# The fourth butterfly level of a Walsh-Hadamard transform, done by TensorE in PSUM

### What is the reference?

```python
def fwht(x):
    n = x.shape[-1]                      # 2048
    x = x.reshape(-1, n)
    h = 1
    while h < n:
        x = x.reshape(-1, n // (2 * h), 2, h)
        a, b = (x[..., 0, :], x[..., 1, :])
        x = jnp.stack([a + b, a - b], axis=-2).reshape(-1, n)
        h *= 2
    return x * (1 / np.sqrt(n))

gate = bitlinear(x, w_gate)
up = bitlinear(x, w_up)
intermediate = jax.nn.silu(gate) * up
return einsum('bsh,oh->bso', act_quant(fwht(intermediate)), weight_quant(w_down))
...
x = x + jnp.tanh(g_ffn[0]) * ffn(layernorm(x))
```

### Which lines change?

The fourth level pairs the slabs 2p and 2p + 1 of the third level's result `fb`. It is no longer computed into `fa`. TensorE multiplies slab 2p by [H | H] and slab 2p + 1 by [H | -H], 256 columns each, and the two are summed in PSUM, so that the sum and the difference come out side by side. The matrix `had` grows to [H | H | -H] (128 x 384) and moves into a buffer shared with earlier stages, so it is loaded once the state-space block is done. The fourth-level work of VectorE and GpSimd is gone, and the load of the last weight waits for the last matmuls of the transform instead.

```diff
-        had = sb("had", [P, P])
+        had = f32(0, 3 * P, of=shared)
...
-        LATER_LOADS = [(ident16[:], "ident16"), (had[:], "had"), (join[:], "join")]
+        LATER_LOADS = [(ident16[:], "ident16"), (join[:], "join")]
...
             sp.wait_ge(x_ssm, TQ)
+            sp.dma_start(had, d["had"]).then_inc(later_loaded, 16)
             load(w_q, "w_q", wq_loaded)
...
                 if q == NQ // 2:
-                    sp.wait_ge(fly4s, TQ + 1)
+                    sp.wait_ge(v_ready, 2 * TQ)
                     load_piece(FIN, 0)
...
-            pe.wait_ge(later_loaded, 16 * len(LATER_LOADS))
+            pe.wait_ge(later_loaded, 16 * (len(LATER_LOADS) + 1))
...
             def hadamard(t):
 
-                for odd, step_done in enumerate((fly4, fly4s)):
-                    pe.wait_ge(step_done, t + 1 if step_done is fly4 or t == 0 else TQ + 1)
-                    for o in range(odd, OT, 2):
-                        last = mm(ps[:, 4 * t + o // 4, (o % 4) * P:(o % 4 + 1) * P], fa[:, o, t * P:(t + 1) * P], had[:], start=True, stop=True)
-                        if o % (OT // 2) == OT // 2 - 1:
-                            last.then_inc(v_ready, 1)
+                pe.wait_ge(fly3, 2 * (t + 1))
+                pe.wait_ge(fly3s, t + 1)
+                for pair in range(OT // 2):
+                    for odd in range(2):
+                        last = mm(ps[:, 4 * t + pair // 2, (pair % 2) * 2 * P:(pair % 2 + 1) * 2 * P], fb[:, 2 * pair + odd, t * P:(t + 1) * P],
+                                  had[:, odd * P:(odd + 2) * P], start=odd == 0, stop=odd == 1)
+                    if pair % (OT // 4) == OT // 4 - 1:
+                        last.then_inc(v_ready, 1)
...
-            def fly_fourth(t):
-
-                s = tokens(t)
-                dve.wait_ge(fly3, 2 * (t + 1))
-                dve.wait_ge(fly3s, t + 1)
-                tt(fa[:, 0::2, s], fb[:, 0::2, s], fb[:, 1::2, s], ALU.add).then_inc(fly4, 1)
-                if t:
-                    tt(fa[:, 1::4, s], fb[:, 0::4, s], fb[:, 1::4, s], ALU.subtract).then_inc(fly4s, 1)
...
-                         4: ((fly_group, 0),), 5: ((fly_third, 0, 1), (fly_second, 1, 0)), 6: ((fly_fourth, 0), (fly_second, 1, 1)),
-                         7: ((fly_group, 1), (fly_third, 1, 0), (fly_second, 1, 2), (fly_third, 1, 1), (fly_fourth, 1))}
+                         4: ((fly_group, 0),), 5: ((fly_third, 0, 1), (fly_second, 1, 0)), 6: ((fly_second, 1, 1),),
+                         7: ((fly_group, 1), (fly_third, 1, 0), (fly_second, 1, 2), (fly_third, 1, 1))}
...
                     fly_begin(t, i)
-                    if t and i == 1:
-
-                        s = slice(0, P)
-                        pool.wait_ge(fly3, 2)
-                        g_tt(fa[:, 1::2, s], fb[:, 0::2, s], fb[:, 1::2, s], ALU.subtract).then_inc(fly4s, 1)
...
-            pool.wait_ge(fly3, 2 * TQ)
-            pool.wait_ge(fly3s, TQ)
-            g_tt(fa[:, 3::4, s], fb[:, 2::4, s], fb[:, 3::4, s], ALU.subtract).then_inc(fly4s, 1)
...
-        "had": had.astype(np.float32), "join": join,
+        "had": np.concatenate([had, had, -had], 1).astype(np.float32), "join": join,
```

More of the change, by code:

```diff
@@ L271, in gated_layers @@
             xn_ready xq_ready xqT_ps xqT_ready adq_ready sbc_ready srep_ps srep_ready gate_ps up_ps gate_scaled silu_done
-            inter_done fly1 fly2 fly2s fly3 fly3s fly4 fly4s v_ready vmul_ready q1_ready vq_ready vqT_ps vqT_ready down_ps x_ffn
+            inter_done fly1 fly2 fly2s fly3 fly3s v_ready vmul_ready q1_ready vq_ready vqT_ps vqT_ready down_ps x_ffn
             vx_ones kproj vproj vcopy k_roped k_added k_moved k_hi k_rest k_mid k_lo q_roped q_added q_moved q_hi q_rest q_mid q_lo
@@ L284, in gated_layers @@
          xn_ready, xq_ready, xqT_ps, xqT_ready, adq_ready, sbc_ready, srep_ps, srep_ready, gate_ps, up_ps, gate_scaled, silu_done,
-         inter_done, fly1, fly2, fly2s, fly3, fly3s, fly4, fly4s, v_ready, vmul_ready, q1_ready, vq_ready, vqT_ps, vqT_ready, down_ps, x_ffn,
+         inter_done, fly1, fly2, fly2s, fly3, fly3s, v_ready, vmul_ready, q1_ready, vq_ready, vqT_ps, vqT_ready, down_ps, x_ffn,
          vx_ones, kproj, vproj, vcopy, k_roped, k_added, k_moved, k_hi, k_rest, k_mid, k_lo, q_roped, q_added, q_moved, q_hi, q_rest,
```

### What did one profiled run look like?

How to read it: one execution, slowest core, us unless ns; L and a number is a source line. 1 busy time by engine, 2 the same in 40 slices (tenths; PEclk the granted TensorE clock), 3 DMA queues, 4 the chain that set the end, 5 groups by cost and what they waited for, 6 DMA issues and landing times.

```text
span 335.5 us, 4603 instructions; the slowest of 8 cores (332.6 to 335.5 us)
## 1 busy us (share of the span) xinstructions
PE 255.5 (76%) x1630; PEld 137.8 (41%) x1630; DVE 262.0 (78%) x432; ACT 197.8 (59%) x304; POOL 139.5 (42%) x109
## 2 busy tenths in 40 slices
PE   5997535297555873839869946498887999999995
PEld 2442224244242442513429916453431444445441
DVE  0698789989899889997589899944569788875575
ACT  1685868897677999867593210272351477676411
POOL 0017673579765997665311976201041111111010
PEclk9789958589969898787998996969996799999999
DMA  7999586002997912200053430473322220000001
GB/s 176 312 334 313 153 153 196 0 0 61 236 210 206 270 24 67 60 1 0 2 156 63 74 63 1 145 124 49 123 43 50 52 49 1 4 1 15 3 2 63
DMA packets 14075, 32.32 MB, mean 96 GB/s; under 512 B 2946, under 2 KB 3938, under 8 KB 13026
## 3 DMA queue, kind: packets, MB, share of 16 engines
q1 hardware_dynamic: 13476, 31.92, 37.2%
q0 software_dynamic: 576, 0.10, 0.2%
HBM read 26.57 MB, written 0.56 MB: 81 GB/s over the span
## 4 chain that ended last, share of the span: by engine, by line
PE 42%; DVE 27%; issue 10%; POOL 9%; ACT 8%; DMA 2%; DVEq 0%; POOLq 0%; SPq 0%
PE ps L670 6%; PE ps L704 5%; PE ps L650 4%; PE ps L401 4%; POOL work L1435 3%; POOL rows_values L1442 3%; DVE shared L1142 3%; PE ps L418 3%; PE ps L397 3%; PE ps L477 2%; DVE work L1320 2%; PE ps L596 2%; DMA shared<-in_w_in 2%; ACT work L829 2%; DVE work L1085 2%
## 5 line engine op out<-in xcount | busy, mean ns | idle before, releaser
L1320 DVE TENSOR_REDUCE work<-ps 128x1 f32<-128x512 f32 x64 | 41.6, 685 | 10.3 <-PE ps L650 10.1
L1442 POOL TENSOR_TENSOR rows_values<-shared,down 128x1024 f32<-128x1024 f32 x15 | 38.2, 2550 | 24.7 <-DVE shared L1142 24.7
L1142 DVE TENSOR_TENSOR_SCAN shared<-ps,rows_values,work 128x256 f32<-128x256 f32 x64 | 45.6, 736 | 2.9 <-POOL work L1435 1.6
L954 ACT ACTIVATE work<-ps 128x1024 f32<-128x1024 f32 x32 | 32.7, 1023 | 19.4 <-PE ps L704 19.0
L457 PE MATMUL ps<-work,rows_t 128*32 128x128 f32 x256 | 12.5, 323 | 36.8 <-DVE work L1085 36.8
L1435 POOL TENSOR_TENSOR work<-work,down 128x1024 f32<-128x1024 f32 x16 | 39.8, 2491 | 1.2 <-DVE work L1075 1.2
L841 ACT ACTIVATE ps<-work,packed 128x256 f32<-128x256 f32 x64 | 29.2, 461 | 17.7 <-DVE shared L1142 15.2
L477 PE MATMUL ps<-rows_values,ident_ones 128*128 128x512 f32 x64 | 36.2, 689 | 3.1 <-POOL rows_values L1442 3.1
L829 ACT ACTIVATE work<-work,packed 128x256 f32<-128x256 f32 x64 | 31.3, 495 | 3.5 <-DVE work L1074 3.5
L397 PE MATMUL ps<-gate 128*128 128x512 bf16 x104 | 27.3, 420 | 4.5 <-ACT work L903 3.3
L769 ACT ACTIVATE work<-work,packed,wrec 128x2048 f32<-128x2048 f32 x13 | 26.9, 2083 | 5.6 <-DVE wrec L1107 5.6
(11 more groups left out here) (200 smaller groups left out, 524.4 us busy)
## 6 DMA issues: line engine op xcount, KB each, us to landing
work<-in_gate SPq DMA_DIRECT2D x2, 2048.0 KB, 19.5
work<-in_up SPq DMA_DIRECT2D x2, 2048.0 KB, 18.7
down<-rows_hbm SPq DMA_DIRECT2D x8, 512.0 KB, 9.8
work<-in_down SPq DMA_DIRECT2D x2, 2048.0 KB, 11.4
work<-work SPq DMA_DIRECT2D x48, 64.0 KB, 2.5
work<-work SPq DMA_DIRECT2D x46, 32.0 KB, 2.0
work<-in_ctx_kv SPq DMA_DIRECT2D x2, 512.0 KB, 6.6
work<-in_x_all SPq DMA_DIRECT2D x1, 1024.0 KB, 18.3
```

Source lines behind the costliest of these rows:

```text
L954: f(pt[:, unit % 4].rearrange("p j c -> p (j c)"), ps[:, 2 + 2 * (unit % 2):4 + 2 * (unit % 2), :].rearrange("p a c -> p (a c)"), ACT.Exp, ...
L1142: v.tensor_tensor_scan(hs[:, n % 2, e, :], decay(k), dbu[:, n % 2, e, :], starts[:, n % 2, e:e + 1], ALU.mult, ALU.add).then_inc(scan_done, 1)
L1320: v.tensor_reduce(mx[:, t, h:h + 1], ps[:, n_max % 2, :], AX.X, ALU.max).then_inc(max_done, 1)
L1442: g.tensor_tensor(prod[:, n % 2], hs[:, n % 2], spread(rows_of(n, 1)), ALU.mult).then_inc(prod_done, 1)
```

### How fast was the old version?

| | before |
|---|---|
| median of 3 runs (lowest to highest) | 337.37 us (336.01 to 338.5) |
| profiled execution: its time, its span on the slowest core | 337.32 us, 335.5 us |
| spans of the 8 cores | 332.6 to 335.5 us |
| mean granted TensorE clock of the cores | 0.872 to 0.892 |
| busy over the span: PE, DVE, ACT, POOL | 255.5, 262.0, 197.8, 139.5 us |
| VectorE's fourth level, sums of the two blocks (L1248) | 2.84 us at 200.12, 1.22 us at 209.92 |
| GpSimd's fourth level (L1481, L1489) | 2.34 us at 199.54, 2.31 us at 209.97 |
| VectorE's reductions (L1269): block 0, block 1 | 2.34 us at 212.75, 2.34 us at 216.01 |
| ScalarE's scaling (L903): block 0, block 1 | 2.30 us at 216.01, 2.30 us at 219.28 |
| warming matmuls behind them, transposes, down projection (PE) | 218.36, 221.32 and 224.31 us (starts) |

### What was predicted before the run?

The prediction took the chain of waits through VectorE as the bound. The down projection was to start 4.4 us earlier, less a little for waits that move in: 337.4 - 4.0 = 333.4 us, 331.8 to 335.8 in 8 of 10 cases.

### Did it help?

The edit saved 0.93% of the run time.

| | before | after |
|---|---|---|
| median of 12 runs (lowest to highest) | 338.0 us (336.01 to 339.64) | 334.95 us (333.8 to 338.96) |
| ratio | | 0.9907, 95% interval 0.9882 to 0.9932 |
| spans of the 8 cores, profiled run | 332.6 to 335.5 us | 328.7 to 333.5 us |
| busy on the slowest core: PE, DVE, POOL | 255.5, 262.0, 139.5 us | 261.5, 257.5, 133.5 us |

The kernel is faster by 3.05 us, or 0.93%. The measured 334.95 us lies inside the predicted range of 331.8 to 335.8 us. The gain is just under the one per cent above which the prediction had put the larger chance (0.60).

A forecast was written before the change was run, and what follows sets the result against it.

The forecast's parts named there:

- both sides of this exchange: Block 1: VectorE spared 1.22 + 1.75 us and ready at about 207.1, not 212.75; TensorE ending at 214.0 against 215.04.
- 6.9 us for a block: Fourth level on TensorE: 32 records of 256 columns at 0.22 us each, about 6.9 us per block.
- TensorE's price in block 0: Block 0 on TensorE: doubled columns, running from 198.2 to 205.1, with block 0 then free of the path.
- the step to full clock: TensorE at block 0: idle gap shrinks from 6.7 to 1.9 us, so full clock was expected, where it sat at 0.52.
- The strongest way to the other side: TensorE at half clock over the doubled columns, block 1 ending near 221, about 343 us; slower by over 1% had 0.05.
- The term that was mis-sized: Start of the down projection: near 220 instead of 224.3, 4.4 us earlier, with 4.0 us taken off the kernel's time.
- the starting value: Time of the whole kernel before the change, from which the forecast subtracted its gain: 337.4 us.

### Why was the prediction nearly right, and which term was too large?

**The main cause of the gain.** The fourth-level sum of the first token block stood in VectorE's own order of work, 2.84 us ahead of the products and levels of the second block. With it gone, the second block's last third-level difference begins 9.46 to 9.49 us after the first block's and not 12.28 or 12.29 us, on all eight cores. With this block alone moved to TensorE the kernel took 334.62 us beside 336.69, a recorded ratio of 0.9887 (0.9835 to 0.9939; the medians alone give 0.9939), and the two differences were again 9.46 to 9.48 us apart. With the second block alone moved it took 335.93 us, a ratio of 0.9973 (0.9935 to 1.0012), and they were 12.28 or 12.29 us apart. Much of the 2.84 us came from GpSimd, whose difference of the same block had begun 0.58 us before VectorE's sum: in the kernel before with that difference left out the sum took 1.21 us, and the two third-level differences were 10.65 us apart.

**The other half of VectorE's saving bought nothing directly.** In the second block 1.22 + 1.75 = 2.97 us of VectorE's work went as well. But TensorE now needs 7.17 us for that block where it needed 3.84 us, starting sooner (0.73 us instead of 1.99 us after the start of the last third-level difference) but ending later (7.9 instead of 5.8 us after it). VectorE waits 0.54 + 2.23 = 2.77 us for it. From the second block's last third-level difference to the end of its last reduction there were 9.15 us before and 9.18 us after. With that block's fourth level left out on TensorE, and its matmuls back at 3.84 us, the stretch from the first block's last third-level difference to the down projection, 26.40 us before and 23.12 us after on average, was 2.96 us shorter again and the kernel took 330.89 us. The prediction had both sides of this exchange: VectorE freed of 2.97 us, and TensorE's block doubled in length and ending only about 1 us sooner than before. It expected 6.9 us for a block, sized from 512-column matmuls of the same type, and 7.17 us were measured.

**TensorE's price in block 0 was free, as predicted, but by luck: the step to full clock failed.** The prediction expected full clock, because TensorE would stand idle for only 1.9 us in front of that block. On six of the eight cores the clock fell. Cores 3, 4, 6 and 7 stood idle for 3.2 us: core 3 had 0.54 from 196 to 198 and 0.61 from 198 to 200, and the block took 8.58 to 8.75 us. Cores 0 and 1 stood idle for 2.17 and 2.52 us: core 0 had 0.65 and 0.50 in the same two stretches, and its two blocks took 16.12 us together, 8.95 without block 1's 7.17. Block 1 began 0.19 to 0.36 us after block 0 on the first four and without a gap on cores 0 and 1, and yet the stretch up to the down projection was the same 23.1 us as on the others. On these two cores a longer block 0 would have held block 1 up at once, and on the four others after a few tenths. The 1.9 us was the slowest core's: in the kernel before TensorE's idle time there was 6.70 us on that core but 5.82 to 8.05 us over the eight, and 4.8 us of it go with the earlier start, which leaves 1.0 to 3.2 us and not 1.9 throughout. Three cores of the changed kernel on TensorE, core 0 with both blocks in one row, core 3 with the clock down, and core 5 without; in brackets the idle time in front:

```profile
195.63 16.12 PE L580 MATMUL ps<-shared,work 128*128 128x256 f32 x64 [2.17 <-DVE work L1243]
...
196.32 8.75 PE L580 MATMUL ps<-shared,work 128*128 128x256 f32 x32 [3.24 <-DVE work L1243]
205.27 7.17 PE L580 MATMUL ps<-shared,work 128*128 128x256 f32 x32 [0.19 <-DVE work L1243]
...
199.53 7.17 PE L580 MATMUL ps<-shared,work 128*128 128x256 f32 x32 [1.61 <-DVE work L1243]
208.48 7.17 PE L580 MATMUL ps<-shared,work 128*128 128x256 f32 x32 [1.78 <-DVE work L1243]
```

The strongest way to the other side, TensorE at half clock over the doubled columns and a loss of seven microseconds, did not come. By what block 0 took beyond 7.17 us, the half clock covered 2.8 to 3.6 us of it (an estimate), and it did not reach block 1.

**The term that was mis-sized** is the 4.4 us by which the down projection was to start earlier, of which 4.0 were to reach the end. The predicted 333.4 us is 1.55 us under the measured 334.95: 0.95 us is this term (4.0 beside 3.05 us), and 0.6 us is the starting value, 337.4 us from three runs, where the twelve runs gave 338.0. The term was read from the slowest core of the kernel before, and holds for that core: from its last third-level difference of block 0 to the down projection it had 27.39 us, and 23.12 us are left, 4.27 less. But 1.5 of these are particular to it and to core 5. There the clock had fallen to half while TensorE waited for the quantised block, and both the seven warming matmuls and the transposes behind them ran slowly. Four other cores had 25.90 us to begin with, and gained 2.8. TensorE in the kernel before, the slowest core and then core 3, which had waited as long and kept its clock, so that the wait alone does not decide it:

```profile
218.36 3.17 PE L397 MATMUL ps<-gate 128*128 128x512 bf16 x7 [3.32 <-ACT work L903]
221.32 3.15 PE L587 MATMUL ps<-ident,work 128*128 128x128 bf16 x32
...
218.38 1.68 PE L397 MATMUL ps<-gate 128*128 128x512 bf16 x7 [3.33 <-ACT work L903]
220.04 1.86 PE L587 MATMUL ps<-ident,work 128*128 128x128 bf16 x24
```

The mean gain over the cores is 26.40 - 23.12 = 3.28 us in this stretch. The kernel gained 3.05 us, and with that it stayed just under one per cent. The comparison is rough, as the kernel's time follows its slowest core and not the mean.

**Why no core has that longer wait any more.** With TensorE's longer second block the first block is scaled before the second ends (at 213.92 and 215.65 us on the slowest core), and the warming matmuls follow at 215.50 us without a gap, at full clock (1.67 us for seven). With block 0 alone moved, and so the second block short again, the gap was back with 3.3 us, the warming matmuls ran at half clock on seven of eight cores, and these cores had 0.24 to 0.57 us more up to the down projection. With the second block alone moved no core had the longer wait, and the stretch was 0.47 us shorter on average than in the kernel before. So the doubled columns return about 0.47 us. This is a mean over eight cores of one profiled execution of each kernel.

**A little is lost further on.** From block 1's update after the down projection to the end of the span the cores have 104.24 us on average before and 104.55 us after. The difference sits in the attention. On cores 4 to 7 the stretch is 105.0 to 105.4 us, on cores 0 to 3 it is 103.8 to 104.1 us. Two rows of the changed kernel's table by stretch, cores 3 and 5, both 31.5 us behind that update; the granted clock is the third figure from the end:

```profile
256.80:260.80 4.00, 4.00 (x33) 1.71 (x31) 3.53 (x6) 2.56 (x4) 1.01 (x2) 0.90 0.22 54
...
260.00:264.00 4.00, 4.00 (x21) 1.51 (x19) 2.51 (x5) 1.63 (x3) 1.01 (x2) 0.56 0.22 55
```

The spell at half clock that the attention has in both kernels ends later on core 5. The other runs point to block 0. More than 105 us, with a granted clock of 0.50 to 0.56 in that stretch of four microseconds, were seen on four, five and five of the eight cores in the three kernels that have block 0's fourth level on TensorE: the changed one, the one with block 0 alone moved, and the one with block 1's level left out (means 104.55, 104.74 and 104.85 us). No core had them in the kernel before, with block 1 alone moved, or with GpSimd's difference left out (means 104.24, 104.03 and 104.39 us). That is one profiled execution of each, and how moving block 0 acts on the clock of the attention is not shown.

### What carries over to other kernels?

Moving work from one engine to another pays for the part that stood in front of other work of the first engine. At the end of its stretch it pays only what the second engine's extra time leaves over, so cost the two places apart. A wait is best read on several cores before it goes into a sum: here the slowest core showed 1.5 us that most cores did not have, and an idle time in front of the matmuls that was up to 1.4 us longer on others. And a sum on VectorE that begins behind one on GpSimd can cost more than twice its own time. Leaving out the GpSimd half alone took 1.6 us off this stretch, though the kernel's time was not told from no change (0.9925 to 1.0008).

### What did the runs show of the hardware?

- VectorE's addition of two SBUF operands of 128x1024 float32 took 1.21 us with GpSimd's difference left out, and 2.84 to 2.85 us when it began behind one that GpSimd had already started. GpSimd's had begun at 199.54 us and ended at 201.88, VectorE's began at 200.12 and ended at 202.96, 1.08 us after GpSimd's end. By the Trainium skill, page "SBUF — State Buffer", section "Who interferes with whom", a VectorE instruction with two SBUF inputs contends with a GpSimd instruction that reads SBUF. The trace agrees, with these numbers.
- Which of the two began first mattered. In block 1 of the same core VectorE's sum of that size began at 209.92 us, 0.05 us before GpSimd's difference, and took 1.22 us. With GpSimd's difference of block 0 left out, VectorE's sum began 0.15 us before another GpSimd sum and took 1.21 us.
- A float32 matmul of 256 columns showed as two records of 0.224 us each at full clock, 0.448 us together. The bf16 matmul of 512 columns in the down projection took 7.07/32 = 0.221 us. By column float32 cost 0.448/256 against 0.221/512, a factor of 4.05. By the Trainium skill, page "FP8 and Floating Point Precision", section "TensorE Precision Notes", true FP32 takes four passes through the array; the measured factor agrees.
- Within one execution of the changed kernel, six cores began the first Hadamard block after 2.17 to 3.25 us of idle time on TensorE and took 8.58 to 8.95 us for it, and cores 2 and 5 began it after 0.99 and 1.61 us and took 7.17. In the kernel before an idle time of 3.3 us ahead of the warming matmuls ended at half clock on cores 5 and 6 and at full clock on cores 1 and 3, so the idle time alone does not decide it.
